# One bfloat16 product for the dense bias of a fused cross-attention, self-attention and mixture-of-experts kernel, and a later z bias for its last group

## The chip, the cores and the metric

The kernel runs on one core of one Trainium2 chip. The metric is the time of one execution on the device in microseconds (us), lower is better; a version is told by the median of its runs. The profiled execution is one further run, and its trace is what the rows below come from. In them PE is TensorE (its matmuls), PEld its weight loads, DVE is VectorE, ACT is ScalarE, POOL is GpSimd, SP is SyncE; a q behind a name (SPq, DVEq) is that engine's instruction queue.

## The reference

The input `x` is 64 batches of 64 tokens of 128 features, 4096 tokens in all. Two residual blocks follow each other:

```python
def _L0_xattn_ref(q, k, v, mask, wq, wk, wv, ln_gamma, ln_beta, dense_w, dense_b):
    qh = split_heads(layernorm(q @ wq, ln_gamma, ln_beta))      # 16 heads of 8
    kh = split_heads(layernorm(k @ wk, ln_gamma, ln_beta))
    vh = split_heads(layernorm(v @ wv, ln_gamma, ln_beta))
    q_prime = relu(qh) + EPS_K
    k_prime = (relu(kh) + EPS_K) * em
    kv = einsum('bhnd,bhne->bhde', k_prime, vh * em)
    z = 1.0 / (einsum('bhnd,bhd->bhn', q_prime, k_prime.sum(axis=-2)) + EPS_K)
    att = einsum('bhnd,bhde,bhn->bhne', q_prime, kv, z)
    out = att @ dense_w + dense_b
    return layernorm(out, ln_gamma, ln_beta)

x = x + _L0_xattn_ref(layernorm(x), ctx, ctx, mask, ...)

h = layernorm(x)
h = h + self_attention(layernorm(h), Wq, bq, Wk, bk, Wv, bv, Wp, bp)   # causal, 16 heads
x = x + h + top_2_of_8_experts(layernorm(h), gate, W1, b1, W2, b2)     # 128 -> 512 -> 128, gelu
```

The change touches `dense_b` in the first block, and the addition of `bp` in the second.

## The kernel before, in words

All five engines run programs written out by hand, with semaphores between them; no scheduler sorts anything. What stands first in an engine's program is issued first, and a waiting instruction holds up all that stands behind it on that engine.

**The groups.** The tokens go through both attentions in 8 groups of 512 (4 tiles of 128 tokens). Group 0 runs its cross-attention alone, at the start. From then on a beat (function `beat(b)` of each engine) interleaves the cross-attention of group b-2, the self-attention of groups b-3 and b-4, and the routing of group b-5 or b-4. The last group (LAST, 7) has its self-attention written out behind the beats; PREV is group 6. Self-attention runs in 8 units to a group: scores (L590 and L592 on PE), their maximum (L1740 on DVE), its subtraction (L597 on PE), exponential (L1043 on ACT), transposes (L606), a copy (L1049 on ACT) and the product with the values (L619). POOL prepares the masked keys `km` of units 1 to 7 in `head_keys` (L1399); there are two buffers of them, so that of unit 7 waits for the scores of unit 5 (semaphore `s_ps`).

**The dense bias.** The weights of the first block are centred, so that a layernorm behind them needs no mean. The bias row is centred too, and split by `centre_bias` on DVE (lines 1570 to 1581) into two float32r rows, `db_hi` and `db_lo`. `dense_bias(k)` on PE then adds each to a bank with a product of a row of ones, two products of one partition by 512 columns for each group (L542, L543), and `dense(k)` (L550) adds the four products of the attention. The raw row lies in `den`, a tile which `invert` (L1667, L1670) later overwrites for group 0. It comes as the last of five transfers of `cross_weights`, on ACT's queue.

**The start.** SP issues the tokens of group 0, then the four transfers of `cross_norms` (L347: gamma and beta of the first block, each broadcast to 128 partitions and as a column), then the weights of the second block and the tokens of group 1. The semaphore `norms_loaded` counts `cross_norms`, and all of them have to be in before POOL's `value_bias(0)` (L1340), DVE's `key_scale(0)` (L1613) and ACT's `q_relu(0)` (L990) start. Behind `value_bias(0)` POOL builds its head masks and computes the three inverse roots of group 0 (L1275); DVE waits for those. Much later POOL builds small tables (`tables()`, L1305 to L1320).

**The last group's self-attention.** Between the units of LAST, DVE computes the first table of blocks for the experts on one partition: L1854, L1888, L1873 (`past`), L1878 (`jumped`), L1880 and so on. POOL computes the keys of units 1 to 7, scatters rows of earlier groups (L1419), and adds `bp` to `zed`, the normalised tokens, in `z_bias` (L1391). `add_residual` on DVE (L1764) needs `z_bias` of its group. When PREV's sum is there, POOL computes `a_scale(PREV)` (L1274, L1275), waits for DVE's offset (`aoff_ok`) and adds the residual, `keep_residual(PREV)` (L1409).

**The experts.** 71 blocks of 128 rows follow, PE at L679 (transposes), L689 and L700 (the two products), the first at about 377.9 us of the profiled span.

## Time and profile before

| | |
|---|---|
| Median of 3 runs | 562.94 us (562.12 to 564.3) |
| Profiled execution, its own time | 568.44 us |
| its span, first to last instruction | 565.6 us |
| mean granted TensorE clock in it | 0.955 of full speed |
| PE busy | 499.3 us, 88% of the span |
| DVE busy | 368.4 us, 65% |
| POOL busy | 341.1 us, 60% |
| ACT busy | 300.5 us, 53% |
| Share of the chain that ended last | PE 57%, DVE 17%, ACT 6%, POOL 5%, DMA 3% |
| L542 and L543, 8 each | 493 ns and 392 ns in the median |

The chain that ended last is followed back from the last instruction, at each step to what released it. A busy time says how long an engine had an instruction under way; the chain says whose time the end depended on.

### The profile page before, as it was taken

The numbers are of one execution on the slowest core, as the hardware profiler recorded it, in microseconds if no ns is written. First come the engines' busy times: TensorE is split into PE (matmuls) and PEld (weight loads), VectorE is DVE, ScalarE is ACT, GpSimd is POOL, SyncE is SP. The second block draws the span as 40 slices with busy tenths as digits, with TensorE's granted clock in tenths as the row PEclk, the third lists the DMA queues.
The fourth block names the chain that finished last, engine by engine and source line by source line (L and its number), as shares of the span: only waits on it lengthen the run. The fifth ranks groups of instructions, "written<-read, shape, count | busy, mean of one in ns | idle before, by whom it ended". The sixth has DMA issues, their size and how long they took to land.

```text
span 565.6 us, 14125 instructions
## 1 busy us (share of the span) xinstructions
PE 499.3 (88%) x4446; PEld 409.3 (72%) x4446; DVE 368.4 (65%) x1162; ACT 300.5 (53%) x911; POOL 341.1 (60%) x416
## 2 busy tenths in 40 slices
PE   4887999999999999999999899899986778999980
PEld 3545767767677677677677776579986768999980
DVE  4767677787577787787677776835653354554465
ACT  4327457566368368368367265446653425565550
POOL 4837359458668678678676686613666564444441
PEclk9999899999799999999999999868997989999995
DMA  5930100101100200200000000044654467676886
GB/s 131 173 93 2 38 2 16 25 1 32 28 20 1 58 21 1 59 15 7 21 15 7 20 11 27 22 123 149 179 155 131 140 156 199 197 208 181 253 272 186
DMA packets 57851, 47.70 MB, mean 84 GB/s; under 512 B 15406, under 2 KB 44465, under 8 KB 57780
## 3 DMA queue, kind: packets, MB, share of 16 engines
q1 hardware_dynamic: 46930, 32.85, 22.3%
q0 software_dynamic: 4320, 8.47, 4.3%
q10 hardware_dynamic: 6530, 5.51, 3.2%
q8 instruction: 37, 0.61, 0.4%
q14 instruction: 34, 0.28, 0.2%
HBM read 35.18 MB, written 12.08 MB: 84 GB/s over the span
## 4 chain that ended last, share of the span: by engine, by line
PE 57%; DVE 17%; issue 7%; ACT 6%; POOL 5%; DMA 3%; DVEq 3%; SPq 1%; another core or an unknown queue 0%; ACTq 0%; POOLq 0%
PE bank L689 12%; PE bank L700 11%; PE bank L592 5%; PE bank L619 4%; ACT places L964 4%; PE bank L514 4%; PE bank L436 3%; PE bank L597 2%; PE bank L606 2%; DVE places L1708 2%; POOL rs L1275 2%; DVE mx L1740 2%; PE bank L679 1%; POOL h_rs L1275 1%; PE bank L507 1%
## 5 line engine op out<-in xcount | busy, mean ns | idle before, releaser
L1087 ACT ACTIVATE mid<-bank,b 128x128 f32<-128x128 f32 x284 | 81.8, 369 | 81.7 <-PE bank L689 57.5
L1431 POOL DMA_INDIRECT result_rows<-back,rows x71 | 69.6, 980 | 82.1 <-DVE back L1952 60.8
L689 PE MATMUL bank<-hT,w 128*128 128x128 f32 x568 | 84.2, 290 | 7.3 <-ACT mid L1087 4.8
L700 PE MATMUL bank<-w,mid 128*128 x568 | 78.6, 281 | 6.1 <-issue 4.7
L689 PEld LDWEIGHTS bank<-hT,w 128*128 128x128 f32 x568 | 74.3, 201 | 10.6 <-ACT mid L1087 7.1
L700 PEld LDWEIGHTS bank<-w,mid 128*128 128x128 f32 x568 | 71.8, 197 | 7.2 <-issue 7.2
L1419 POOL DMA_INDIRECT sorted_rows<-send,slot_u x64 | 64.2, 1004 | 16.4 <-issue 16.4
L1399 POOL TENSOR_TENSOR km<-kb,head 128x512 f32<-128x512 f32 x56 | 58.3, 1047 | 24.5 <-ACT kb L1024 13.4
L619 PEld LDWEIGHTS bank<-vbd,pT 128*128 128x128 f32 x512 | 65.2, 197 | 7.5 <-ACT pT L1049 4.1
L592 PE MATMUL bank<-km,qbd 128*128 128x512 f32 x128 | 68.5, 618 | 0.0
L619 PE MATMUL bank<-vbd,pT 128*128 128x36 f32 x512 | 65.8, 276 | 0.9 <-ACT pT L1049 0.9
L1941 DVE TENSOR_SCALAR hT<-bank,cols 128x128 f32<-128x128 f32 x71 | 28.9, 408 | 46.0 <-PE bank L679 21.5
L1740 DVE TENSOR_REDUCE mx<-bank 128x8 fp32r<-128x512 f32 x64 | 43.3, 685 | 18.4 <-PE bank L592 16.6
L1049 ACT COPY pT<-bank 128x512 f32<-128x512 f32 x64 | 37.6, 588 | 24.1 <-PE bank L619 17.4
L1043 ACT ACTIVATE pr<-bank 128x512 f32<-128x512 f32 x64 | 38.7, 606 | 18.9 <-PE bank L597 18.0
L1947 DVE TENSOR_TENSOR plain<-bank,b 128x128 f32<-128x128 f32 x71 | 20.5, 288 | 36.1 <-PE bank L700 25.0
L964 ACT ACTIVATE places<-bank 128x128 f32<-128x128 f32 x128 | 34.3, 299 | 17.5 <-PE bank L550 12.1
L606 PEld LDWEIGHTS bank<-ident,pr 128*128 128x128 f32 x256 | 31.8, 150 | 13.4 <-issue 9.0
L606 PE MATMUL bank<-ident,pr 128*128 128x128 f32 x256 | 40.7, 283 | 0.7 <-ACT pr L1043 0.7
L597 PE MATMUL bank<-mx,neg_ident 128*128 128x512 f32 x64 | 33.6, 527 | 4.4 <-DVE mx L1740 4.3
L436 PEld LDWEIGHTS bank<-wx,places 128*128 128x128 f32 x192 | 25.1, 203 | 9.4 <-ACT places L945 3.5
L436 PE MATMUL bank<-wx,places 128*128 128x128 f32 x192 | 27.9, 293 | 3.9 <-DVE wx L1567 1.8
(213 smaller groups left out, 988.5 us busy)
## 6 DMA issues: line engine op xcount, KB each, us to landing
w<-in_L_ffn_exp_W_dram SPq DMA_DIRECT2D x79, 256.0 KB, 3.8
rows<-sorted_rows SPq DMA_DIRECT2D x71, 65.0 KB
places<-result_rows ACTq DMA_DIRECT2D x12, 256.0 KB
places<-in_x_dram SPq DMA_DIRECT2D x8, 256.0 KB
places<-in_ctx_dram SPq DMA_DIRECT2D x8, 256.0 KB
out_dram<-acc ACTq DMA_DIRECT2D x8, 256.0 KB, 2.3
result_rows<-back,rows POOLq DMA_INDIRECT x71
sorted_rows<-send,slot_u POOLq DMA_INDIRECT x64
```

The source lines that it names most:

```text
L436: last = pe.matmul(t4(psum[:, :])[:, t, :], lhsT[:, t * P:t * P + P], rhs, start=True, stop=True)
L592: pe.matmul(bank_n[:, :], qbd[u][:, n % 2, n // 2, :], km[n % 2][:, :, :], start=False, stop=True).then_inc(s_ps, 1)
L606: last = pe.transpose(probT_bank[:, j * P:j * P + P], pr[:, n % 2, j * P:j * P + P], ident[:, :])
L619: last = pe.matmul(pv_bank[:, hp * W:hp * W + W].rearrange("p (b c) -> p b c", b=BPT), pT[:, j, :], vbd[u][:, t, :, hp, :], start=True, st ...
L689: last = pe.matmul(hidden[pair % 3][:, c % 2 * P:c % 2 * P + P], w1[s % 4][:, c * P:c * P + P], hT[s % 4][:, :], start=True, stop=True)
L700: last = pe.matmul(result[s % 2][:, 0:D], mid[s % 2][:, c, :], w2[:, bass.ds(expert, 1), c, :].rearrange("p o d -> p (o d)"), start=c == 0 ...
L964: last = A(t4(squares)[:, t, :], t4(psum[:, :])[:, t, :], ACT.Square, scale=D ** -0.5, accum_out=sums[:, at + t:at + t + 1])
L1087: A(mid[s][:, c, :], hidden[(2 * i + c // 2) % 3][:, c % 2 * P:c % 2 * P + P], ACT.Gelu, bias=b1[:, bass.ds(expert, 1), c]).then_inc(mid_o ...
L1399: G.tensor_tensor(km[n % 2][:, :, :], kb[u][:, n % 2, t * S:t * S + S].unsqueeze(1).broadcast_to([P, HG, S]), head8[:, :].unsqueeze(2).bro ...
L1419: G.indirect_dma_start(out=sorted_dram, out_offset=bass.IndirectOffsetOnAxis(ap=slot_u[u][:, j, t:t + 1], axis=0), in_=send[u][:, t, j, :] ...
L1431: G.indirect_dma_start(out=result_dram, out_offset=bass.IndirectOffsetOnAxis(ap=rows[s][:, D:D + 1].bitcast(U32), axis=0), in_=back[i % BA ...
L1740: V.tensor_reduce(mx[:, n % 2, :], score_bank[n % 2][:, :].rearrange("p (h k) -> p h k", h=HG), AX.X, ALU.max).then_inc(mx_ok, 1)
```

## The change

Four things change.

1. `dense_bias(k)` is one bfloat16 product in place of two float32r ones. Its stationary operand `three` has 96 partitions: ones in partitions 0, 32 and 64, zeros elsewhere. Its moving operand `db_bf` has in these three partitions the bfloat16 value of the centred bias, that of what is left over, and that of what is left over then.
2. The bias comes broadcast to all 128 partitions (`db_b`, the whole of `den`), as fifth transfer of `cross_norms` on SP's queue, and no longer on ACT's.
3. `centre_bias` now works on 128, 96 and 32 partitions, in nine instructions, and stands behind `x_offset(1)` and ahead of `invert(0)`. The negated identity stays where it was.
4. On POOL `z_bias(LAST)` moves from ahead of `head_keys(LAST, 7)` to behind `a_scale(PREV)` and the wait for `aoff_ok`.

```diff
-        ones_r = sb("ones_r", [1, P], F32R)
+        three = sb("three", [3 * Q, P], BF16)
...
-        db_raw = den[0:1, :, :].rearrange("p f n -> p (f n)")
-        db_sum = sb("db_sum", [1, 1])
-        db_row = sb("db_row", [1, D])
-        db_hi = sb("db_hi", [1, D], F32R)
-        db_lo = sb("db_lo", [1, D], F32R)
+        db_b = den[:, :, :].rearrange("p f n -> p (f n)")
+        db_sum = sb("db_sum", [P, 1])
+        db_bf = sb("db_bf", [3 * Q, D], BF16)
...
         cross_weights = [
...
-            (db_raw[:, :], row(a["L0_xattn_dense_b"])),
         ]
         cross_norms = [
...
+            (db_b[:, :], row(a["L0_xattn_dense_b"]).broadcast_to([P, D])),
         ]
...
                 def dense_bias(k):
                     pe.wait_ge(att_ok[1], k + 1)
-                    pe.matmul(t4(F1[:, :]), ones_r[:, :], over_t(db_hi[:, :]), start=True, stop=True)
-                    pe.matmul(t4(F1[:, :]), ones_r[:, :], over_t(db_lo[:, :]), start=False, stop=True,
-                              skip_group_check=True)
+                    pe.matmul(t4(F1[:, :]), three[:, :], over_t(db_bf[:, :]), start=True, stop=True)
...
                 head_keys(LAST, 6)
-                z_bias(LAST)
                 head_keys(LAST, 7)
                 a_scale(PREV)
                 pool.wait_ge(aoff_ok, PREV + 1)
+                z_bias(LAST)
                 keep_residual(PREV)
...
+                def negate_identity():
+                    dve.wait_ge(ident_ok, 1)
+                    V.tensor_scalar(neg_ident[:, :], ident[:, :], -1.0, None, ALU.mult)
+
                 def centre_bias():
-                    dve.wait_ge(ident_ok, 1)
-                    V.tensor_reduce(db_sum[:, :], db_raw[:, :], AX.X, ALU.add)
-                    V.tensor_scalar(neg_ident[:, :], ident[:, :], -1.0, None, ALU.mult)
+                    V.tensor_reduce(db_sum[:, :], db_b[:, :], AX.X, ALU.add)
                     dve.drain()
                     V.tensor_scalar(db_sum[:, :], db_sum[:, :], -1.0 / D, None, ALU.mult)
                     dve.drain()
-                    V.tensor_scalar(db_row[:, :], db_raw[:, :], db_sum[:, :], None, ALU.add)
-                    dve.drain()
-                    V.tensor_copy(db_hi[:, :], db_row[:, :])
-                    dve.drain()
-                    V.tensor_tensor(db_lo[:, :], db_row[:, :], db_hi[:, :].bitcast(F32), ALU.subtract)
+                    V.tensor_scalar(db_b[:, :], db_b[:, :], db_sum[:, :], None, ALU.add)
+                    dve.drain()
+                    V.tensor_copy(db_bf[:, :], db_b[0:3 * Q, :])
+                    dve.drain()
+                    V.tensor_tensor(db_b[0:3 * Q, :], db_b[0:3 * Q, :], db_bf[:, :], ALU.subtract)
+                    dve.drain()
+                    V.tensor_copy(db_bf[Q:2 * Q, :], db_b[Q:2 * Q, :])
+                    V.tensor_copy(db_bf[2 * Q:3 * Q, :], db_b[2 * Q:3 * Q, :])
+                    dve.drain()
+                    V.tensor_tensor(db_b[2 * Q:3 * Q, :], db_b[2 * Q:3 * Q, :], db_bf[2 * Q:3 * Q, :], ALU.subtract)
+                    dve.drain()
+                    V.tensor_copy(db_bf[2 * Q:3 * Q, :], db_b[2 * Q:3 * Q, :])
+                    dve.drain()
...
-                V.memset(ones_r[:, :].bitcast(F32), 1.0)
+                V.memset(three[:, :], 0.0)
+                dve.drain()
+                for n in range(3):
+                    V.memset(three[n * Q:n * Q + 1, :], 1.0)
...
                 x_offset(0)
-                centre_bias()
+                negate_identity()
                 mask_columns(0)
...
                 x_offset(1)
+                centre_bias()
                 invert(0)
```

On DVE, the stretch of group 0 between the spread of its key-value products (`kvz`) and the first division, before:

```order
L1659 TENSOR_TENSOR kvz<-bank,head 128x4x16x8 x2
L1548 SCALAR_TENSOR_TENSOR x_off<-mv,x_rs 128x4
L1667 TENSOR_SCALAR den<-bank 128x128
L1670 RECIPROCAL den<-den 128x128
L1677 TENSOR_TENSOR places<-bank,den 128x512 x2
```

The same stretch on DVE with the change; `den` is the tile that holds the bias up to the last of these rows:

```order
L1666 TENSOR_TENSOR kvz<-bank,head 128x4x16x8 x2
L1545 SCALAR_TENSOR_TENSOR x_off<-mv,x_rs 128x4
L1572 TENSOR_REDUCE db_sum<-den 128x1
L1574 TENSOR_SCALAR db_sum<-db_sum 128x1
L1576 TENSOR_SCALAR den<-den,db_sum 128x128
L1578 CAST db_bf<-den 96x128
L1580 TENSOR_TENSOR den<-den,db_bf 96x128
L1582 CAST db_bf<-den 32x128
L1583 CAST db_bf<-den 32x128
L1585 TENSOR_TENSOR den<-den,db_bf 32x128
L1587 CAST db_bf<-den 32x128
L1674 TENSOR_SCALAR den<-bank 128x128
```

Nine instructions now stand between the second group's offset and the first instruction of `invert(0)`.

On POOL, around the last two units of LAST, before (`km` are the keys, the row that adds `bp_b` is `z_bias`):

```order
L1399 TENSOR_TENSOR km<-kb,head 128x512
L1391 TENSOR_TENSOR places<-places,bp_b 128x512
L1399 TENSOR_TENSOR km<-kb,head 128x512
L1274 TENSOR_SCALAR e_ve<-e_mv 128x4
L1275 TENSOR_TENSOR e_rs<-e_ve,minus_half 128x4
L1409 TENSOR_TENSOR acc<-x,places 128x512
L1431 DMA result_rows<-back,rows 8192x128 x6
```

And with the change:

```order
L1396 TENSOR_TENSOR km<-kb,head 128x512 x2
L1271 TENSOR_SCALAR e_ve<-e_mv 128x4
L1272 TENSOR_TENSOR e_rs<-e_ve,minus_half 128x4
L1388 TENSOR_TENSOR places<-places,bp_b 128x512
L1406 TENSOR_TENSOR acc<-x,places 128x512
L1428 DMA result_rows<-back,rows 8192x128 x6
```

The keys of units 6 and 7 now follow each other, and the z bias stands behind the inverse root of PREV, ahead of its residual.

## Rows read from the trace of the kernel before

**Rows 1.** Chain that ended last, the start: start us, us, what.

```profile
2.40 0.51 SPq L347
...
3.90 6.74 DMA cols<-in_L_xattn_ln_beta_dram
...
10.70 1.04 POOL vb L1340
...
28.69 0.62 ACT places L994
```

**Rows 2.** The same chain, a beat in the middle.

```profile
195.89 0.42 PE bank L542
```

**Rows 3.** PE in order of time, that beat; columns: start us, us, engine and line, what.

```profile
195.82 0.49 PE L542 MATMUL bank<-db_hi,ones_r 1*128 1x512 f32 x1
...
196.48 0.39 PE L590 MATMUL bank<-causal,ident_bf 128*128 128x512 bf16 x1
196.71 1.02 PE L592 MATMUL bank<-km,qbd 128*128 128x512 f32 x2
```

**Rows 4.** POOL in order of time, the last group's self-attention.

```profile
360.89 1.27 POOL L1391 TENSOR_TENSOR places<-places,bp_b 128x512 f32<-128x512 f32 x1
362.11 1.04 POOL L1399 TENSOR_TENSOR km<-kb,head 128x512 f32<-128x512 f32 x1
...
377.21 1.26 POOL L1409 TENSOR_TENSOR acc<-x,places 128x512 f32<-128x512 f32 x1 [1.13 <-DVE e_off L1548]
386.75 1.07 POOL L1431 DMA_INDIRECT result_rows<-back,rows  x1 [8.27 <-DVE back L1952]
```

**Rows 5.** DVE in order of time, the same stretch.

```profile
359.69 3.82 DVE L1873 TENSOR_TENSOR past<-block_i,last_block 1x328 f32<-1x328 f32 x1
363.59 0.49 DVE L1878 TENSOR_TENSOR jumped<-past,jump 1x328 f32<-1x328 f32 x1
...
392.86 0.68 DVE L1764 TENSOR_TENSOR places<-bank,places 128x512 f32<-128x512 f32 x1
```

**Rows 6.** PE in order of time, the same stretch.

```profile
357.04 0.46 PE L597 MATMUL bank<-mx,neg_ident 128*128 128x512 f32 x1
...
359.97 0.46 PE L597 MATMUL bank<-mx,neg_ident 128*128 128x512 f32 x1
...
360.50 1.02 PE L592 MATMUL bank<-km,qbd 128*128 128x512 f32 x2
...
365.37 0.80 PE L597 MATMUL bank<-mx,neg_ident 128*128 128x512 f32 x1 [2.53 <-DVE mx L1740]
...
370.54 0.77 PE L597 MATMUL bank<-mx,neg_ident 128*128 128x512 f32 x1
```

**Rows 7.** Busy time by stretch: stretch, length, busy by engine, granted clock, DMA share, GB/s.

```profile
152.00:156.00 4.00, 4.00 (x14) 2.91 (x13) 1.11 (x2) 0.41 (x4) 1.77 (x2) 0.50 0.01 4
...
368.00:372.00 4.00, 4.00 (x16) 3.39 (x15) 2.25 (x6) 1.12 (x2) 0.00 (x0) 0.50 0.42 96
...
380.00:384.00 4.00, 4.00 (x21) 4.00 (x20) 1.55 (x5) 2.38 (x8) 0.00 (x0) 0.50 0.33 84
```

**Rows 8.** DVE in order of time, the start.

```profile
8.41 0.27 DVE L1572 TENSOR_REDUCE db_sum<-den 1x1 f32<-1x128 f32 x1
...
9.46 0.22 DVE L1579 CAST db_hi<-db_row 1x128 fp32r<-1x128 f32 x1
9.75 0.28 DVE L1581 TENSOR_TENSOR db_lo<-db_row,db_hi 1x128 fp32r<-1x128 f32 x1
...
25.00 0.29 DVE L1667 TENSOR_SCALAR den<-bank 128x128 f32<-128x128 f32 x1 [0.55 <-PE bank L514]
```

**Rows 9.** POOL in order of time, the last and longest of its start-up tables.

```profile
26.29 0.49 POOL L1270 TENSOR_SCALAR_AFFINE_SELECT upto<-upto 1x256 f32<-1x256 f32 x1
```

**Rows 10.** DMA issues of the start: what, KB each, us from issue to landing.

```profile
gamma_b<-in_L_xattn_ln_gamma_dram SPq DMA_DIRECT2D x1, 64.0 KB, 4.9
beta_b<-in_L_xattn_ln_beta_dram SPq DMA_DIRECT2D x1, 64.0 KB, 5.9
```

More of the change, by code:

```diff
@@ L78, in xattn_attention_moe @@
         ident = sb("ident", [P, P])
+        Q = P // 4
         ident_bf = sb("ident_bf", [P, P], BF16)
```

## The prediction

> **What bounds the kernel now.** I read the page first: PE is busy 88% of the span and holds 57% of the chain that ended last, so time taken off PE counts only where that chain runs over PE. Then I followed the chain through three stretches.
>
> At the start it does not run over PE. It waits for the last transfer that `norms_loaded` counts, issued at 3.90 and in 6.74 us later, at 10.64; `value_bias(0)` on POOL starts at 10.70, and the reader is to see that nothing lies between the two [rows 1]. Head masks and the three roots of group 0 follow back to back on POOL, DVE waits for them, so what comes later here comes later everywhere.
>
> In a beat it runs over the dense bias itself: L542 is on the chain for 0.42 us [rows 2]. In the order of PE, L542 starts at 195.82 and the next product that is not the bias, L590, at 196.48 [rows 3]. PE is at work without a break from there to the next stall, so these 0.66 us are paid.
>
> In the last group it stalls on DVE. `past`, a product over 328 elements on one partition, takes 3.82 us; `jumped`, of the same size right behind it, takes 0.49 [rows 5]. Over the whole of `past` POOL is busy with one instruction after the other, the z bias from 360.89 and the keys of unit 7 from 362.11 to 363.15, and `past` ends at 363.51, 0.36 behind POOL's last [rows 4, 5]. PE meanwhile has nothing to do for 2.53 us, until DVE's maximum of unit 5 lets L597 start at 365.37 [rows 6]. Behind this idle time the granted clock is 0.50, the lower level of 1.2 GHz [rows 7], and a unit, counted from one L597 to the next, takes 5.17 us in place of 2.93 [rows 6].
>
> **The change, part by part.** The sum is made against the profiled execution, 568.44 us (span 565.6 and 2.84 around it), which stands 5.5 above the median of 562.94; I carry the differences over to the median.
>
> *One product for two.* A bfloat16 product of 512 columns is L590; it is followed 0.22 us later by the next one, as 196.48 and L592 at 196.71 show [rows 3], and I take 0.24 with its weight load. That leaves 0.66 - 0.24 = 0.42 us in each of groups 1 to 7, 2.9 in all. In group 0 nothing is gained: the dense products there wait for ACT's copy, which runs from 28.69 to 29.31 [rows 1] while the bias is being written. Bounds for the seven: 0.29 each if POOL's root of the output, held up by a key product, is what is late next (2.0), 0.44 each, and a little more where the clock is low (3.3).
>
> *The bias comes as a fifth transfer of `cross_norms`.* It is issued at about 4.37, half a microsecond behind the last. Each transfer of that queue lands behind the one ahead: gamma at 2.40 + 4.9 = 7.3, beta, issued 0.55 behind it, at 2.95 + 5.9 = 8.85, the last at 10.64 [rows 1, 10], so 1.55 us from the first broadcast to the second, and 0.9 for each of the two columns. The fifth is a broadcast like beta. Bounds 0.9 and 1.55; I take 1.2 later, and all of it on the chain. That ACT's queue has one transfer less gives nothing, since POOL is late anyway. The half microsecond on SP's queue ahead of the second block's weights and of group 1's tokens lies beside more than 5 us of slack.
>
> *The split behind the second group's offset.* The old split from the sum to the second cast took 9.46 - 8.41 = 1.05 us (with the negation, which stays behind, so this is roomy), a cast costs 9.75 - 9.46 = 0.29 with its drain, a subtraction 0.28 and 0.08 for the drain [rows 8]. New: 1.05 + 0.29 + 0.36, then casts of 0.22 and 0.29, a subtraction of 0.36, a cast of 0.29: 2.86 us. Where it now stands DVE was idle for 0.55 us, before `invert(0)` at 25.00 [rows 8]. So `invert(0)` comes 2.3 us later, and with it the divisions, the transposes and group 0. What stands behind it on DVE (both divisions, the clearing of the self-attention's tiles) moves too, and PE waits for the divisions. Bounds: 1.9, if partitions 0 to 95 cost no more than one and the negation is worth 0.2 to 0.4; and 3.3, because of POOL. The old split ran while POOL waited, up to 10.70; the new one runs beside POOL's tables, of which the longest is an instruction of 0.49 us [rows 9], and 3.3 is two such waits.
> A rule speaks against the change here. The Trainium skill, "SBUF — State Buffer", section "Who interferes with whom", says that VectorE and GpSimd share one pair of SBUF ports under an exclusive lock, that copies, casts and scalar operations in their two-port modes want it, and that the second to issue waits for the whole of the other's instruction. By that, most of the nine new instructions could meet a table, and this term would stand at its upper end, 3.3.
>
> *The new `three`.* Four short memsets for one, ahead of the first statistics, for which DVE waits 0.85 us on a transfer. Nothing.
>
> *The z bias of the last group.* Without it, POOL ends the keys of unit 6 at about 360.9. The keys of unit 7 wait for the scores of unit 5, L592 from 360.50 for 1.02 us [rows 6], so until 361.5. In the 0.6 us between, `past` has its turn and ends at about 361.3, not 363.51: 2.2 us. `jumped` then starts at 361.4, just ahead of the keys of unit 7. If it gets through, all 2.2 us are gained and PE is idle for 0.3 us in place of 2.53; if it waits for the keys, which take 1.04, 1.1 us are gained and PE is idle for 1.4. I take the middle, 1.7. That `past` waits for POOL rather than being slow by itself is what the pair of 3.82 and 0.49 says.
> The same section of the Trainium skill has a two-input VectorE operation from SBUF contend with GpSimd's reads, and the trace agrees: 3.82 against 0.49 us. It also lets the one that issues first go first, which would give `jumped` its turn: 2.2 in place of 1.7.
> In its new place the z bias runs where `keep_residual(PREV)` ran, from 377.21; that now starts 1.3 later, ends at 379.8, and POOL's next work is at 386.75 [rows 4]. Who waits for either is `add_residual(LAST)`, at 392.86 [rows 5]. So it costs nothing; if the experts' blocks came 9 us earlier, cover would still be about 4 us.
>
> *The clock.* With 0.3 to 1.4 us of idle time in place of 2.53, I expect that the clock keeps its upper level over units 6 and 7. These two took 5.17 and about 4.6 us; at 2.9 to 3.5 us each, 3.4 us are gained. The rows of the experts don't stop it: they too follow from DVE's table, which comes as much earlier. A second low stretch, in the first expert blocks [rows 7], costs some 3.5 us more; I leave it as it is and keep it for the range.
>
> Sum: + 1.2 + 2.3 - 2.9 - 1.7 - 3.4 = - 4.5 us. On the profiled execution that is 563.9; on the median, 558.4. The step to the median needs the timed runs to have the last group's low stretch. The profiled one has others, such as 152 to 156 us, wholly at 0.50 [rows 7], and these at half their length may well be the 5.5 us that it is longer by. Not shown, but likely.
>
> **The rivals.**
> *The edits as summed, the clock as it was.* Either the timed runs never had the low stretch, or it comes all the same. Then only + 3.5 - 2.9 - 1.7 = - 1.1 us: 561.8. For it: low stretches also stand behind shorter idle times elsewhere, as that from 149 us. Against: over all the beats, with their many gaps of under a microsecond, the clock fell only twice.
> *The saved product is caught up.* POOL's or DVE's work stands ready just behind PE's, so only 0.2 us of each 0.42 reaches the end: with the clock as it was, 563.4 (- 1.1 + 1.6 = + 0.5). Against it: behind the bias the chain stays on PE for 5 us.
> *The start costs more than the rest gives: slower.* The split takes 3.3, the transfer 1.55, and PE, now idle for 2.4 us in group 0 while it waits for the divisions, goes to the lower clock, which draws out the dense products and then the row of filling products ahead of `h_T(0)` past their 1.3 us of slack: + 2.5. With the clock of the last group as it was and 1.1 for the z bias: + 1.55 + 3.3 + 2.5 - 2.9 - 1.1 = + 3.4, 566.3. It decides from the point where PE's idle time at the start costs the clock.
>
> **How the numbers follow.** The forecast has 0.47, the clock as it was 0.30, the caught-up product 0.10, the slow start 0.13. The forecast's own range is 555 to 560.5: its low end is the second low stretch gone as well. For 8 in 10 I take 555.0 to 564.5, which holds the first three cases but for their edges and leaves out most of the fourth. 0.5%, 2.8 us, is what a measurement of this kernel can tell from no change. Faster by more, under 560.1: 0.90 of the forecast and a fifth of the second case, 0.48. Slower by more, over 565.8: two thirds of the fourth and the edge of the third, 0.10. Within it: 0.42.
>
> **What would show it.** Right: one PE row for the bias with L590's successor 0.22 to 0.24 behind it; `value_bias(0)` at 11.6 to 12.2; `invert(0)` another 2.3 later; `past` under 2 us; PE idle before unit 5's L597 under 1.5 us, and a granted clock of 1.00 from there to the end of LAST. Wrong: `past` as long as it was, for then something else held it; a low clock around 30 us; or L590 no nearer to the transposes than before.

## The result, and the profile after

The changed kernel takes 557.09 us in the median of ten runs (551.85 to 557.97), the kernel before 563.24 beside it (558.86 to 565.08); the ratio is 0.9884, 95% interval 0.985 to 0.9919. That is 1.2% faster, 6.2 us between the medians, against the 4.5 us that the sum had. The profiled execution took 557.64 us, its span 555.7. The profiled execution of the kernel before, 568.44 us, is one of its slow runs, those over 1.5% above the fastest of their series; the ratios and the mean clocks below leave such runs out, but the rows of before can't.

The page of the kernel after, busy time by engine, share of the span and instructions:

```profile
PE 492.1 (89%) x4438; PEld 406.4 (73%) x4438; DVE 372.3 (67%) x1169; ACT 300.0 (54%) x911; POOL 343.3 (62%) x416
```

PE lost 7.2 us of busy time, though most of the start and of the last group now runs at other clocks, so this is no measure of the product alone. Lines of PE, ACT and POOL are 3 lower in the kernel after (L589 is L592 of before), those of DVE mostly 7 higher.

The chain that ended last, the start of the kernel after (start us, us, what):

```profile
4.37 7.02 DMA den<-in_L_xattn_dense_b_dram
...
11.46 1.04 POOL vb L1337
```

The bias is now the transfer that everything waits for, and `value_bias(0)` comes at 11.46 in place of 10.70 [rows 1].

DVE in order of time, the split in its new place; columns as in [rows 5]:

```profile
25.11 0.28 DVE L1572 TENSOR_REDUCE db_sum<-den 128x1 f32<-128x128 f32 x1
...
25.70 0.38 DVE L1576 TENSOR_SCALAR den<-den,db_sum 128x128 f32<-128x128 f32 x1
26.57 0.22 DVE L1578 CAST db_bf<-den 96x128 bf16<-96x128 f32 x1 [0.50 <-issue]
26.87 0.29 DVE L1580 TENSOR_TENSOR den<-den,db_bf 96x128 f32<-96x128 f32 x1
27.23 0.45 DVE L1582 CAST db_bf<-den 32x128 bf16<-32x128 f32 x1
...
28.64 0.29 DVE L1674 TENSOR_SCALAR den<-bank 128x128 f32<-128x128 f32 x1
```

From the first of the nine to `invert(0)` it is 3.53 us. Three places are longer than their like: 0.38 us at 25.70, 0.45 at 27.23, where the next cast of the same size takes 0.22, and 0.50 us of nothing before 26.57. All seven profiles of kernels with the split in this place have the same three (0.37 to 0.40, 0.45 to 0.46, 0.50). POOL in order of time, the same stretch, from the first of its tables there to the last:

```profile
25.79 0.20 POOL L1314 MEMSET ones_bf<- 128x128 bf16 x1
26.05 0.20 POOL L1315 MEMSET before<- 128x128 bf16 x1
26.33 0.29 POOL L1267 TENSOR_SCALAR_AFFINE_SELECT before<-before 128x128 bf16<-128x128 bf16 x1
...
27.11 0.49 POOL L1267 TENSOR_SCALAR_AFFINE_SELECT upto<-upto 1x256 f32<-1x256 f32 x1
```

The long cast ends at 27.68, 0.08 behind POOL's select, which ends at 27.60; the gap before 26.57 lies beside POOL's memsets and first select.

PE in order of time, behind the split:

```profile
30.78 1.96 PE L535 MATMUL bank<-ident,places 128*128 128x128 f32 x8 [2.50 <-DVE places L1684]
```

And the busy time by stretch of the kernel after (stretch, length, busy by engine, granted clock, DMA share, GB/s):

```profile
26.00:30.00 4.00, 1.77 (x108) 1.45 (x96) 3.00 (x9) 0.91 (x3) 1.35 (x4) 1.00 0.87 181
31.00:33.00 2.00, 2.00 (x9) 1.18 (x7) 1.65 (x3) 0.84 (x2) 0.00 (x0) 0.50 0.96 278
33.00:37.00 4.00, 3.63 (x13) 2.41 (x13) 2.19 (x5) 1.53 (x9) 0.07 (x1) 0.50 0.20 39
...
364.00:368.00 4.00, 4.00 (x21) 2.48 (x22) 3.48 (x12) 1.89 (x4) 0.00 (x0) 1.00 0.18 40
368.00:372.00 4.00, 3.28 (x29) 2.99 (x29) 2.71 (x11) 2.50 (x4) 1.98 (x3) 1.00 0.64 169
...
376.00:380.00 4.00, 4.00 (x39) 4.00 (x37) 1.75 (x7) 3.15 (x11) 1.07 (x1) 1.00 0.59 143
380.00:384.00 4.00, 4.00 (x38) 4.00 (x37) 1.55 (x5) 2.44 (x9) 1.96 (x2) 1.00 0.57 159
```

Two things are to be seen. PE idles for 2.50 us at the start, and the clock is 0.50 behind it, at 1.2 GHz, where the forecast had it at the upper level. The idle time before L535 is 2.26 to 3.05 us in the six profiles that have the split there and nothing to fill it, and the clock falls behind it in all six. In the last group and the first experts' blocks the clock is 1.00 all through, where [rows 7] had 0.50 twice.

PE in a beat, the product that is left and its two successors:

```profile
239.16 0.38 PE L541 MATMUL bank<-db_bf,three 96*128 96x512 bf16 x1
239.38 0.38 PE L587 MATMUL bank<-causal,ident_bf 128*128 128x512 bf16 x1
```

0.22 us from the one to the other, where [rows 3] had 0.66.

The last group of the kernel after: DVE, then POOL, then PE, each in order of time.

```profile
360.38 1.61 DVE L1880 TENSOR_TENSOR past<-block_i,last_block 1x328 f32<-1x328 f32 x1
362.07 0.49 DVE L1885 TENSOR_TENSOR jumped<-past,jump 1x328 f32<-1x328 f32 x1
...
384.36 0.68 DVE L1771 TENSOR_TENSOR places<-bank,places 128x512 f32<-128x512 f32 x1
```

```profile
359.60 0.96 POOL L1416 DMA_INDIRECT sorted_rows<-send,slot_u  x1 [0.30 <-issue]
360.58 1.05 POOL L1396 TENSOR_TENSOR km<-kb,head 128x512 f32<-128x512 f32 x1
362.29 1.17 POOL L1396 TENSOR_TENSOR km<-kb,head 128x512 f32<-128x512 f32 x1 [0.66 <-PE bank L589]
...
371.25 1.26 POOL L1388 TENSOR_TENSOR places<-places,bp_b 128x512 f32<-128x512 f32 x1 [0.59 <-DVE e_off L1545]
```

```profile
363.85 0.48 PE L594 MATMUL bank<-mx,neg_ident 128*128 128x512 f32 x1 [0.32 <-DVE mx L1747]
...
366.51 0.46 PE L594 MATMUL bank<-mx,neg_ident 128*128 128x512 f32 x1
...
369.21 0.46 PE L594 MATMUL bank<-mx,neg_ident 128*128 128x512 f32 x1
```

`past` is 1.61 us and ends at 361.99, 0.36 behind the keys of unit 6; `jumped` gets through ahead of the keys of unit 7; PE idles for 0.32 us; and units 5 and 6 take 2.66 and 2.70. The z bias runs later and still lies 12 us ahead of the `add_residual` that needs it.

**Where the time went.** Four marks cut the span: the transposes ahead of `h_T(0)` (PE, L559 or L556), the count of rows (L670 or L667), the first experts' product (L689 or L686), the end. Lengths in us, each worked out from the starts of these rows in one profiled execution; the last three columns come from experiments told of below:

| stretch | before | after | before again | after again | z only | bias only | split early |
|---|---|---|---|---|---|---|---|
| start to `h_T(0)` | 38.3 | 43.3 | 37.8 | 44.1 | 39.1 | 42.5 | 39.1 |
| to the count of rows | 306.7 | 302.3 | 307.9 | 301.0 | 305.0 | 302.1 | 299.2 |
| to the first experts' product | 32.9 | 26.3 | 30.2 | 26.3 | 27.3 | 30.0 | 26.3 |
| experts | 187.7 | 183.8 | 185.9 | 183.5 | 180.5 | 180.7 | 181.7 |
| span | 565.6 | 555.7 | 561.8 | 554.9 | 551.9 | 555.2 | 546.3 |

For the first pair: the start is 5.0 us longer, 0.76 for the transfer, 2.88 for the split (`invert(0)` is 14.30 us behind `value_bias(0)` before and 17.18 after) and 1.4 behind it; the beats are 4.4 shorter, the last group 6.6, and the experts 3.9, of which at most the second low stretch of [rows 7] belongs to the change. The beats hold 10.2 us of low clock in both profiles, so it isn't the clock that shortens them. In the second pair the four differences are + 6.3, - 6.9, - 3.9 and - 2.4 us: each of them differs from one pair to the next by 1.3 us or more.

`invert(0)` follows `value_bias(0)` by 14.30 to 15.29 us in the six kernels that don't have the split at its new place, and by 17.18 to 18.59 in the seven that do, 14.7 and 17.6 in the mean: 2.9 us, as in the first pair.

### The profile page after: what moved, and what is told of

Read it like the earlier page. It is cut to its first block, busy times and chain, and to the rows that moved or that the text cites. A ratio compares the mean times of both kernels' runs of the same rounds, so it can differ in the third digit from the quotient of the medians.

```text
span 555.7 us, 14121 instructions
## 1 busy us (share of the span) xinstructions
PE 492.1 (89%) x4438; PEld 406.4 (73%) x4438; DVE 372.3 (67%) x1169; ACT 300.0 (54%) x911; POOL 343.3 (62%) x416
## 4 chain that ended last, share of the span: by engine, by line
PE 55%; DVE 17%; issue 8%; ACT 6%; POOL 5%; DMA 3%; DVEq 3%; SPq 2%; ACTq 0%; POOLq 0%
PE bank L686 13%; PE bank L697 11%; PE bank L589 4%; ACT places L961 4%; PE bank L513 4%; PE bank L616 4%; PE bank L435 3%; PE bank L594 2%; DVE places L1715 2%; PE bank L506 2%; POOL rs L1272 2%; DVE mx L1747 2%; PE bank L603 2%; POOL h_rs L1272 1%; PE bank L535 1%
## 5 line engine op out<-in xcount | busy, mean ns | idle before, releaser
L686 PE MATMUL bank<-hT,w 128*128 128x128 f32 x568 | 83.6, 288 | 6.7 <-issue 4.3
L686 PEld LDWEIGHTS bank<-hT,w 128*128 128x128 f32 x568 | 73.9, 200 | 9.8 <-issue 6.1
L1416 POOL DMA_INDIRECT sorted_rows<-send,slot_u x64 | 66.2, 1034 | 16.3 <-issue 16.0
L616 PEld LDWEIGHTS bank<-vbd,pT 128*128 128x128 f32 x512 | 63.1, 191 | 7.5 <-ACT pT L1046 4.1
L589 PE MATMUL bank<-km,qbd 128*128 128x512 f32 x128 | 65.4, 592 | 0.0
L616 PE MATMUL bank<-vbd,pT 128*128 128x36 f32 x512 | 64.0, 271 | 0.9 <-ACT pT L1046 0.9
L1747 DVE TENSOR_REDUCE mx<-bank 128x8 fp32r<-128x512 f32 x64 | 43.3, 685 | 9.3 <-PE bank L589 7.4
L603 PE MATMUL bank<-ident,pr 128*128 128x128 f32 x256 | 39.5, 277 | 0.7 <-ACT pr L1040 0.7
L603 PEld LDWEIGHTS bank<-ident,pr 128*128 128x128 f32 x256 | 30.5, 145 | 12.3 <-issue 7.7
L991 ACT COPY places<-bank 128x256 f32<-128x256 f32 x16 | 8.8, 631 | 44.8 <-PE bank L535 44.8
```

What stands on the lines that cost most here:

```text
L589: pe.matmul(bank_n[:, :], qbd[u][:, n % 2, n // 2, :], km[n % 2][:, :, :], start=False, stop=True).then_inc(s_ps, 1)
L603: last = pe.transpose(probT_bank[:, j * P:j * P + P], pr[:, n % 2, j * P:j * P + P], ident[:, :])
L616: last = pe.matmul(pv_bank[:, hp * W:hp * W + W].rearrange("p (b c) -> p b c", b=BPT), pT[:, j, :], vbd[u][:, t, :, hp, :], start=True, st ...
L686: last = pe.matmul(hidden[pair % 3][:, c % 2 * P:c % 2 * P + P], w1[s % 4][:, c * P:c * P + P], hT[s % 4][:, :], start=True, stop=True)
L1416: G.indirect_dma_start(out=sorted_dram, out_offset=bass.IndirectOffsetOnAxis(ap=slot_u[u][:, j, t:t + 1], axis=0), in_=send[u][:, t, j, :] ...
L1747: V.tensor_reduce(mx[:, n % 2, :], score_bank[n % 2][:, :].rearrange("p (h k) -> p h k", h=HG), AX.X, ALU.max).then_inc(mx_ok, 1)
```

## The experiments

Diffs that are against the kernel before say so; the others are against the changed one.

**Each half alone.** `z_only` is the kernel before with part 4 of the change; `bias_only` is the changed kernel without it.

```diff
                 head_keys(LAST, 6)
-                z_bias(LAST)
                 head_keys(LAST, 7)
                 a_scale(PREV)
                 pool.wait_ge(aoff_ok, PREV + 1)
+                z_bias(LAST)
```

> The kernel before with the z bias of the last group moved and nothing else. Theory (port and clock): the table product on DVE (1x328, 3.82 us before) ends about 0.4 us behind the keys of unit 6, in under 2 us; PE's idle time ahead of unit 5's L597 falls from 2.53 us to under 1.5; the clock stays at 1.00 from there to the first expert blocks; 7 to 9 us faster than before (9.2 us by the stretch from 344 us to the third expert block in the two traces). Rival (no clock effect in timed runs): 1.7 to 2.2 us faster only. Rival (the gain belongs to the bias product): under 1 us.

> The changed kernel with the z bias of the last group at its old place: bias transfer, split and product alone. Theory: the start loses 3.6 us up to the inverse of the denominators, plus up to 2 us of low clock behind PE's idle time there; seven groups give back 0.42 us each, 2.9; in sum 1 to 3 us slower than before, and the table product on DVE again near 3.8 us. Rival (the product is worth more than its seven gaps, because the beats' low stretches go away too): 1 us or more faster than before.

Measured: z only 554.45 us beside 560.47, ratio 0.9864 (0.9816 to 0.9913); bias only 556.44, 0.9926 (0.9888 to 0.9965). Both halves are faster by themselves, and they don't add up: 1.4% and 0.7% against 1.2% together. The table shows where a sum of medians goes astray: in each of the two profiles the experts' stretch is 5 us or more shorter than in those of before, and neither changes a line of it. `bias_only` was expected to be 1 to 3 us slower, and it is faster. The start did lose what was expected (42.5 us in place of 38.3), but the beats gave 4.6 in place of 2.9, the last group 2.9 though the z bias is at its old place, and the experts' stretch 6.9. The rival that its expectation names gets the size right, but not by its reason, since the beats of `bias_only` have 10.2 us of low clock, as in the profile of before. `z_only`, expected 7 to 9 us faster, is so by the ratio (7.6) and not by the medians (6.0).

DVE in `z_only`, then in `bias_only`, each in order of time, and the clock of the last group of `bias_only` by stretch:

```profile
360.16 1.14 DVE L1873 TENSOR_TENSOR past<-block_i,last_block 1x328 f32<-1x328 f32 x1
```

```profile
359.27 3.82 DVE L1880 TENSOR_TENSOR past<-block_i,last_block 1x328 f32<-1x328 f32 x1
363.17 0.49 DVE L1885 TENSOR_TENSOR jumped<-past,jump 1x328 f32<-1x328 f32 x1
```

```profile
364.00:368.00 4.00, 3.05 (x6) 1.52 (x7) 2.24 (x9) 0.60 (x1) 0.00 (x0) 0.57 0.05 10
368.00:372.00 4.00, 4.00 (x29) 3.17 (x28) 3.29 (x12) 1.08 (x2) 0.09 (x1) 1.00 0.54 143
```

With the z bias back in its old place, `past` is as long as it was, to 0.01 us; with the z move alone it is 1.14 us, and PE isn't idle at all before unit 5's L597. So the shorter wait of `past` is due to the z move and to nothing else in the change. That the last group of `z_only` takes 27.3 us and not 26.3 goes with a low clock at 348.9 to 352.4, which only `z_only`, `z_behind_keys` and `fill_tail` have there. But in `bias_only` the low clock behind the same stall is gone by 368, where [rows 7] has 0.50 for the whole of 368 to 372.

**The z bias directly behind the keys of unit 7** (`z_behind_keys`, against the kernel before). It tells the wait of `past` apart from anything that the new place behind the root does.

```diff
                 head_keys(LAST, 6)
-                z_bias(LAST)
                 head_keys(LAST, 7)
+                z_bias(LAST)
                 a_scale(PREV)
```

> The kernel before with the z bias of the last group directly behind the keys of unit 7, so POOL has as much to do in this stretch as before, in another order. Theory (DVE's table product needs a gap between POOL's instructions): the gap opens while POOL waits for the scores of unit 5, the table product ends in under 2 us, and 6 to 9 us are gained, up to 1 less than with the move behind the root, since the z bias then lies beside the table's last steps. Rival (it is the amount of POOL's work): no faster than before, the table product above 3 us.

Measured: 555.2 us, 0.991 (0.9871 to 0.9948), 5 us in place of the 6 to 9 expected; `past` 1.14 us, last group 28.0 us. The gain needs only that the z bias is out of the way of `past`, not that POOL has less to do. That the place behind the root is better still, 0.9864, is inside the intervals.

**The split at its old place** (`split_early`): the broadcast is the last transfer on ACT's queue, and `centre_bias` stands behind `x_offset(0)`.

```diff
         cross_weights = [
...
+            (db_b[:, :], row(a["L0_xattn_dense_b"]).broadcast_to([P, D])),
         ]
         cross_norms = [
...
-            (db_b[:, :], row(a["L0_xattn_dense_b"]).broadcast_to([P, D])),
         ]
...
                 x_offset(0)
                 negate_identity()
+                centre_bias()
...
                 x_offset(1)
-                centre_bias()
                 invert(0)
```

> The changed kernel with the bias broadcast on ACT's queue, as last of the transfers of the cross weights, and the split where it was before the change, behind the first group's offset, where DVE has 3.8 us of idle time and POOL runs nothing. Theory: the start loses nothing (value_bias at 10.7, the inverse of the denominators at about 25.0), no low clock near 30 us, and the 2.9 us of the product stay: 4 to 6 us faster than the changed kernel, 10 to 12 faster than before. Rival (a broadcast of 64 KB holds up the weights, so that group 0's projections become late): the weights' sum starts 1 us later or more and 1 to 2 us of this are lost.

Measured: 548.44 us (546.5 to 553.55), 0.9787 (0.9729 to 0.9844), the fastest version of all; the interval doesn't touch that of the change. DVE in its trace, first the subtraction of the split, beside `value_bias(0)`, then `invert(0)`, and behind that the busy time by stretch:

```profile
11.42 1.12 DVE L1580 TENSOR_TENSOR den<-den,db_bf 96x128 f32<-96x128 f32 x1
...
25.77 0.29 DVE L1674 TENSOR_SCALAR den<-bank 128x128 f32<-128x128 f32 x1 [0.55 <-PE bank L513]
```

```profile
28.00:33.00 5.00, 4.20 (x26) 2.68 (x27) 3.97 (x7) 2.39 (x10) 0.23 (x2) 1.00 0.91 192
33.00:37.00 4.00, 4.00 (x20) 1.77 (x19) 2.81 (x11) 0.00 (x0) 0.97 (x1) 1.00 0.50 132
```

From `value_bias(0)` to `invert(0)` it is 14.41 us (11.36 to 25.77), 0.1 more than in the profile of before and inside the 14.30 to 15.29 above; so the split costs nothing that can be seen there, and 2.9 us where the change puts it. Nowhere does PE wait for the divisions longer than 0.34 us, and the clock is 1.00 where the kernel after has 0.50. And `value_bias(0)` started at 11.36 with no fifth transfer in its queue, so 0.7 us of difference in its landing is no proof of a cost.

**Filling products in group 0's idle time** (`fill_group0`), which compute nothing that is used:

```diff
                 linear_attention(0, 1)
+                keep_busy(11)
                 attention_T(0, 0)
```

> The changed kernel with eleven filling products (128x512 bfloat16, results unused) on PE between group 0's linear attention and its transposes, where PE was idle for 2.5 us. Theory (PE's idle time there costs the clock): the granted clock stays at 1.00 behind 30 us, group 0's h transposes come 1.2 to 1.6 us earlier than in the changed kernel (43.3 us), and the total is 0.5 to 2 us shorter. Rival (the low clock at the start is hidden beside other engines, the later beats decide): total within 0.5 us of the changed kernel.

Measured: 550.54 us, 0.9828 (0.9785 to 0.987). Its clock by stretch:

```profile
31.00:33.00 2.00, 1.46 (x10) 0.86 (x9) 1.65 (x3) 1.14 (x2) 0.00 (x0) 1.00 0.89 241
33.00:37.00 4.00, 3.75 (x21) 2.26 (x22) 2.36 (x5) 1.25 (x9) 1.19 (x2) 1.00 0.33 77
```

No low clock, and from `value_bias(0)` to `h_T(0)` 30.5 us in place of 31.8 in the kernel after, with the same 17.2 up to `invert(0)` in both. So the clock at the start costs about 1.4 us, and filling PE's idle time takes it away. The total was expected to gain 0.5 to 2 us on the changed kernel; what it leads by beyond that lies outside this stretch.

**The product issued twice** (`product_twice`); the second writes what the first did:

```diff
                     pe.matmul(t4(F1[:, :]), three[:, :], over_t(db_bf[:, :]), start=True, stop=True)
+                    pe.matmul(t4(F1[:, :]), three[:, :], over_t(db_bf[:, :]), start=True, stop=True)
```

> The changed kernel with the bfloat16 bias product issued twice into the same bank, each as a start, so that the result is that of one. Theory (PE is the bound there): each of groups 1 to 7 grows by the 0.22 us of one product, 1.5 us in all, up to 2 with its share of issue gaps. Rival (the saved product's time was caught up by another engine): under 0.5 us.

Measured: 554.68 us, 0.989 (0.9855 to 0.9925), no difference that the times can tell. PE's rows can tell it. Counted from the bias of one group to that of the next, at full clock, a beat is 42.64 us in the kernel before (195.82 to 238.46), 42.10 after (197.07 to 239.16 is 42.09; its repeat has 42.11 twice) and 42.25 with the product twice (194.87 to 237.12). The same two beats, where they have no low clock, take 42.56 to 42.68 us in all five profiles with the old product and 42.00 to 42.11 in the seven others with the new one. The rows of the experiment:

```profile
194.87 0.38 PE L541 MATMUL bank<-db_bf,three 96*128 96x512 bf16 x1
195.09 0.38 PE L542 MATMUL bank<-db_bf,three 96*128 96x512 bf16 x1
195.30 0.38 PE L588 MATMUL bank<-causal,ident_bf 128*128 128x512 bf16 x1
```

A product of 0.22 us more makes the beat 0.15 longer (0.14 to 0.25 against the seven), so most of PE's time there reaches the end, and what is saved is not caught up by another engine.

**The transfer not counted by `norms_loaded`** (`own_count`): the bias is loaded right behind `cross_norms` with a semaphore of its own, for which only the split waits.

```diff
         cross_norms = [
...
-            (db_b[:, :], row(a["L0_xattn_dense_b"]).broadcast_to([P, D])),
         ]
...
+                sp.dma_start(db_b[:, :], row(a["L0_xattn_dense_b"]).broadcast_to([P, D])).then_inc(db_loaded, 16)
                 for dst, src in other_weights[0:4]:
...
                 def centre_bias():
+                    dve.wait_ge(db_loaded, 16)
```

> The changed kernel with the bias transfer at the same place of the queue but counted by a semaphore of its own, for which only the split waits. Theory: value_bias(0) starts at 10.7 us instead of 11.46, everything behind it 0.8 us earlier, the split unchanged, total 0.8 us shorter than the changed kernel, short of what the clock adds. Rival (the landing of the fourth transfer is itself delayed by the fifth): value_bias(0) stays within 0.2 us of 11.46.

Measured: 550.47 us, 0.984 (0.9796 to 0.9884). `value_bias(0)` starts at 10.10, but in `bias_only`, where the transfer is counted, at 10.08. It starts at 9.83 to 11.36 with four counted transfers (seven profiles, mean 10.5) and at 9.97 to 11.62 with five (six, mean 10.9). The transfer costs some 0.4 us, in a spread of 1.5; the times can't confirm it.

**Memsets in the place of the z bias** (`gap_memset2`, a single run): two memsets of a tile that is no longer used, between the keys of units 6 and 7.

```diff
                 head_keys(LAST, 6)
+                step(G.memset(vb[:, :, :], 0.0))
+                step(G.memset(vb[:, :, :], 0.0))
                 head_keys(LAST, 7)
```

> The changed kernel with two memsets of a dead tile (128x512 float32) on GpSimd between the keys of units 6 and 7 of the last group, so that GpSimd is busy again, but reads nothing. Theory after the rule of the Trainium skill, SBUF — State Buffer, that a two-input VectorE operation contends with GpSimd's reads alone: the table product on DVE still ends about 0.4 us behind the keys of unit 6, in 1.6 us, as in the changed kernel. Rival (any GpSimd instruction holds it up): it lasts until the memsets or the keys of unit 7 are done, 2.6 us or more, and PE's idle time ahead of unit 5's L594 is over 1 us.

Measured: 554.61 us. DVE, then POOL, in order of time:

```profile
356.88 1.61 DVE L1882 TENSOR_TENSOR past<-block_i,last_block 1x328 f32<-1x328 f32 x1
358.57 0.49 DVE L1887 TENSOR_TENSOR jumped<-past,jump 1x328 f32<-1x328 f32 x1
```

```profile
357.09 1.05 POOL L1396 TENSOR_TENSOR km<-kb,head 128x512 f32<-128x512 f32 x1
358.07 0.53 POOL L1507 MEMSET vb<- 128x512 f32 x1
358.66 0.52 POOL L1508 MEMSET vb<- 128x512 f32 x1
359.26 1.04 POOL L1396 TENSOR_TENSOR km<-kb,head 128x512 f32<-128x512 f32 x1
```

POOL is as busy behind the keys of unit 6 as it was with the z bias, and `past` and `jumped` are 1.61 and 0.49 as without it. So it is not a busy POOL that holds `past`, but what POOL does: it ended 0.36 us behind the keys again (358.50 against 358.14), and neither memset held it or `jumped`.

**Filling products ahead of unit 5** (`fill_tail`, against the kernel before), ten, whose result is not used; the z bias stays where it was. It asks how much of the gain is the clock.

```diff
                 probs_values(LAST, 3)
+                for _ in range(10):
+                    pe.matmul(F2[:, :], ident_bf[:, :], causal[:, :].unsqueeze(1).broadcast_to([P, HG, S]),
+                              start=True, stop=True)
                 subtract_max(LAST, 5)
```

> The kernel before with ten filling products (128x512 bfloat16, 0.22 us each, results unused) on PE ahead of unit 5's L597, where it was idle for 2.53 us; the z bias stays where it was, so DVE is as late as before. Theory (the idle time costs the clock, and the clock is over half of what the move of the z bias gains): the table product again 3.8 us, unit 5's maximum as late, but the clock at 1.00 over units 6 and 7; 2 to 5 us faster than before. Rival (the move's gain is DVE's 2.2 us and little else): within 0.5 us of before.

Measured: 559.6 us, 0.9951 (0.9921 to 0.9982). DVE in order of time:

```profile
358.93 2.37 DVE L1876 TENSOR_TENSOR past<-block_i,last_block 1x328 f32<-1x328 f32 x1
361.37 1.18 DVE L1881 TENSOR_TENSOR jumped<-past,jump 1x328 f32<-1x328 f32 x1
```

Unit 5 takes 2.74 us here (L597 at 364.00 and 366.74), so the clock stayed up; the last group takes 29.5 us, 0.7 less than in the repeat of the kernel before and 3.2 more than after. `past` was expected to take 3.8 us again and didn't. An earlier unit fell to the lower clock in this profile, at 347.5 to 350.9 us, which cost time of its own and stands beside a shift of DVE against POOL: `past` starts behind the keys of unit 6 here, and ahead of them in the kernel before. The experiment shows 0.2% to 0.8% for keeping PE busy with the z bias left in place, less than `z_only` has. The profile of `z_only` has the same early low stretch and the same shift, so the two can be set side by side: from unit 4's L597 to unit 5's it is 4.68 us here and 2.70 there. So some 2.0 us of what the z move gives is the wait alone, with the clock up in both; up to 0.2 of it can be the filling products' own, since they run until L597 starts.

**Both kernels again** (`before_again`, a single run, and `after_again`).

> The kernel before, a second profile. Theory (PE's 2.53 us of idle time in the last group costs the clock every time): the same idle time, and a low stretch right behind it of 3.4 us at least. If the trace of before was typical, 10 us of low clock there and a span near 565; if it was an unlucky one, 3.4 us of it and a span near 558. Rival (the low clock there was a matter of that run): none.

> The changed kernel once more, timed beside the same runs of before as the next kernel. Theory: 1.0 to 1.5% faster than before, low clock near 30 us again, none between unit 5 and the third expert block.

Measured: before 564.54 us; after 556.48 (554.59 to 559.36) beside 563.07, ratio 0.9915 (0.9872 to 0.9957): 1.2% between the medians and 0.9% by the ratio, where 1.0 to 1.5% was expected. The clock of the kernel before in its last group, by stretch, in this second profile:

```profile
364.00:368.00 4.00, 1.86 (x4) 1.01 (x5) 3.29 (x10) 0.88 (x2) 0.00 (x0) 0.82 0.01 2
368.00:372.00 4.00, 4.00 (x18) 2.65 (x17) 2.25 (x6) 1.09 (x2) 0.00 (x0) 0.75 0.27 67
372.00:376.00 4.00, 3.28 (x29) 2.99 (x29) 2.70 (x11) 2.53 (x4) 2.01 (x3) 1.00 0.89 248
```

`past` took 3.83 us and PE idled for 2.54, as in [rows 5, 6]. But the low clock lasted 3.4 us in all (a clock of 0.82 over 4 us is 1.4 us at half speed, 0.75 is 2.0), not 10.2, and unit 5 took 4.33 us, not 5.17. The second low stretch, behind 378 us, was not there.

## Why the prediction held, and where its terms were off

The time lay inside the range and within 1.3 us of the forecast. That it came so near is in part luck: in the first pair of profiles the start lost 5.0 us where the sum had 3.5, the beats gave 4.4 for 2.9, the last group 6.6 for 5.1, and the experts' stretch, for which the sum had nothing, 3.9. The three places where the change was expected to act are the right ones. Term by term:

- **The transfer, + 1.2.** 0.76 in the first pair of profiles, below the lower bound of 0.9, so that `value_bias(0)` came at 11.46, ahead of the 11.6 to 12.2 named as a sign; some 0.4 over all of them. What was wrong was to take the distance between two landings in one queue as their cost: the fifth was issued at 4.37 and in after 7.02 us, only 0.28 later in flight than the fourth before it [rows 1].
- **The split, + 2.3.** 2.88 us, in the upper half of 1.9 to 3.3. What came on top is in the rows: 0.09 in the scalar operation (0.29 in `split_early`), 0.23 in the long cast and some 0.4 in the gap, all beside POOL's tables, and none of the three is there in `split_early`, whose casts lie beside POOL's head masks of some 0.20 us each. They were the reason given for the upper bound, and it deserved more weight. No run moved the tables away and left the split, so that they are the cause is likely and not shown. The rule of the Trainium skill ("SBUF — State Buffer", "Who interferes with whom") that I set against the change there put this term at 3.3; the trace lies between the two: three of the nine places show a wait, not most.
- **The clock at the start, 0 in the forecast.** This is the step that failed: the forecast had no low clock around 30 us and named it as a sign that it was wrong. The idle time of 2.50 us came, the clock went to 0.50 behind it, and it cost about 1.4 us, as `fill_group0` shows; the rival had 2.5. The slower rival's mechanism was there, and was outweighed.
- **One product for two, - 2.9.** Too small: the beat is 0.54 us shorter, 3.8 over seven groups. The product's own distance to its successor fell by 0.44; the remaining 0.1 is no more than kernels with the same product differ by (up to 0.12), and nothing here shows where it comes from. The rival in which it is caught up fell: `product_twice` lengthens the beat.
- **The z bias, - 1.7.** 2.21: `past` 3.82 to 1.61, with `jumped` at its 0.49. `jumped`, of which I wasn't sure, started at 362.07, ahead of the keys of unit 7 at 362.29, and got through, while the keys took 1.17 in place of 1.04: that is the order of issue by which the Trainium skill's rule had given 2.2. For `past` the order can't be read off (below). PE's idle time of 0.32 us is the 0.3 that was worked out for that case.
- **The clock in the last group, - 3.4.** In the first pair of profiles it is more: units 5 and 6 went from 5.17 and 4.6 to 2.66 and 2.70, 4.4 us, and the second low stretch went too. In the repeat it is less, since there unit 5 had 4.33. The steady part is on the side of after: the last group takes 26.3 us in all seven profiles of kernels that have the new split product and the moved z bias, and 32.9, 30.2 and 30.0 in those that have neither move nor filling products (before, its repeat, `bias_only`). So - 3.7 to - 6.6 for wait and clock together, where I had - 5.1. With some 2.0 us for the wait (`fill_tail` beside `z_only`), an estimate of 1.7 to 4.6 is left for the clock: how long the low stretch lasts is what makes this term large or small.
- **The step to the median.** I took for likely that the timed runs had the low stretch. The mean clock bears it out in part: over 47 runs of the kernel before, 0.963; `bias_only` 0.963 (12 runs), `z_only` 0.972 (6), `z_behind_keys` 0.969 (12). Both parts together have 0.966 (12) and 0.964 (8), with the low clock at the start in it. Within the 47, span and mean clock go together (correlation - 0.66), with 3.1 us for 0.01 of clock. That the z move raises the clock and the bias does not is what the theory says; it is a correlation, not a proof.

**What stays open.** The experts' stretch takes 185.3 to 187.7 us in the three profiles without either part of the change and 179.9 to 184.1 in the ten others, with the same program. Of 71 blocks, counted from 0, those from 14 to 28 take 46.9 to 50.7 us, those from 29 to 41 take 28.3 to 31.5 and the last 15 take 45.1 to 47.8; the low clock comes there at moments that differ from profile to profile. The difference between the profiles is larger than any term of the sum, it was not in my prediction, and no run here holds it fixed; the ratios of all edits contain it. It is also why neither the halves nor the small edits add up, and why I don't rank `own_count`, `fill_group0` and `z_only` against each other.

## What to carry to other kernels

Put new work where its engine waits for something else that is late anyway: nine instructions cost nothing that could be seen beside the wait for POOL's roots; at their place 15 us later they cost 2.9 us and a fall of the clock, though there too DVE had been idle, for 0.55 us. Where an instruction takes eight times as long as its twin of the same size, look at what the other engine did over exactly that time, and try moving that. And count an effect at the stretch where it acts, over several profiles: a change of 0.1 to 0.5 us a beat is plain in the distance of two rows and invisible in the median of a kernel whose clock wanders.

## What the runs showed of the hardware

- `past`, when held, ends 0.36 to 0.37 us behind an instruction of POOL: `past` ended at 363.51 with POOL at 363.15, at 361.99 with POOL at 361.63, and at 361.30 with POOL at 360.93 in `fill_tail`, whatever number of two-tile products and sums of POOL it had been held through (three, one, two). In `split_early` the subtraction that takes 0.29 us in the kernel after takes 1.12, from 11.42 to 12.54, beside `value_bias(0)` from 11.36 to 12.40.
- `past` stands at 360.38 and the keys of unit 6 at 360.58, and it is `past` that waits. But POOL's scatter was under way from 359.60 to 360.56. Whether the scatter already held `past`, or the keys overtook it, no run here shows; where `past` starts behind the keys, as in `z_only` (360.16, the keys at 359.88), it waits for their end all the same.
- Behind the same idle time the low clock can last three times as long: 10.2 us, 3.4 and 3.4 behind 2.53 to 2.54 us of idle PE in the two profiles of before and in `bias_only`. Where 3.4 us of it fall in the middle of a beat they cost 1.45 us: such beats take 43.54 to 43.59 us where the others have 42.09 to 42.11 (kernel after and its repeat).
